# Evicting transposed weights on VectorE instead of ScalarE

**Profiler page.** The page is one execution under the profiler, slowest core; times in us unless marked ns, Lnnn a source line. Parts: engine busy times, 40 slices in busy tenths (PEclk is TensorE's granted clock), DMA queues, the critical chain, the costliest instruction groups (busy, mean ns, idle before and its releaser), DMA issues.

```text
span 3367.1 us, 40428 instructions; the slowest of 8 cores (3351.5 to 3367.1 us)
## 1 busy us (share of the span) xinstructions
PE 2850.1 (85%) x16601; PEld 1445.6 (43%) x16601; DVE 236.7 (7%) x513; ACT 831.4 (25%) x950; POOL 243.4 (7%) x460
## 2 busy tenths in 40 slices
PE   5773588889999999999999729989999999999990
PEld 4662344444444444444444314434444444444440
DVE  1112211100000000000000032220000000000002
ACT  4552333322222222222222223320000000000012
POOL 2220011100000000000000000000000000000000
PEclk9985799999999999999999959999999999999995
DMA  8994455556566656666656432322222222222212
GB/s 111 145 135 99 97 110 113 101 114 124 125 125 125 125 115 122 123 124 125 125 120 125 119 105 95 107 88 75 75 75 76 75 75 75 75 75 75 75 57 94
DMA packets 89169, 347.15 MB, mean 103 GB/s; under 512 B 10904, under 2 KB 10976, under 8 KB 70560
## 3 DMA queue, kind: packets, MB, share of 16 engines
q0 software_dynamic: 64800, 218.73, 35.2%
q10 hardware_dynamic: 14976, 92.28, 6.6%
q1 hardware_dynamic: 9216, 33.56, 2.8%
HBM read 361.83 MB, written 109.05 MB: 140 GB/s over the span
## 4 chain that ended last, share of the span: by engine, by line
PE 76%; ACT 6%; DMA 4%; issue 3%; DVE 3%; SPq 0%; ACTq 0%; DVEq 0%; POOLq 0%
PE PA L602 30%; PE PB L602 30%; PE PT L566 4%; PE PA L506 3%; PE PA L514 3%; PE PB L514 3%; PE PB L506 3%; ACT WTB L577 2%; DMA X1R<-x 2%; ACT WTB L473 1%; DMA X1R<-x1s 1%; ACT TS L338 1%; DVE X1F L367 1%; DVE X1F L674 1%; DVE X1F L399 1%
## 5 line engine op out<-in xcount | busy, mean ns | idle before, releaser
L602 PE MATMUL PA<-HB,WTB 128*128 128x512 bf16 x2560 | 569.0, 382 | 13.2 <-DMA WTB<-h1t 6.7
L602 PE MATMUL PB<-HB,WTB 128*128 128x512 bf16 x2560 | 564.0, 380 | 0.0
L602 PE MATMUL PA<-GB,WTB 128*128 128x512 bf16 x2048 | 451.9, 380 | 6.4 <-DMA WTB<-h2t 6.4
L602 PE MATMUL PB<-GB,WTB 128*128 128x512 bf16 x2048 | 449.9, 379 | 0.0
L602 PEld LDWEIGHTS PA<-HB,WTB 128*128 128x128 bf16 x2560 | 250.4, 99 | 311.4 <-issue 23.0
L602 PEld LDWEIGHTS PB<-HB,WTB 128*128 128x128 bf16 x2560 | 249.4, 98 | 293.7 <-issue 2.2
L577 ACT COPY WTB<-PT 128x1024 bf16<-128x1024 bf16 x288 | 282.5, 1013 | 219.4 <-PE PT L566 215.3
L602 PEld LDWEIGHTS PA<-GB,WTB 128*128 128x128 bf16 x2048 | 199.5, 98 | 242.3 <-issue 9.7
L602 PEld LDWEIGHTS PB<-GB,WTB 128*128 128x128 bf16 x2048 | 198.9, 98 | 234.3
L566 PE MATMUL PT<-IDB,WSB 128*128 128x128 bf16 x2304 | 164.4, 219 | 105.2 <-ACT WTB L577 100.2
L566 PEld LDWEIGHTS PT<-IDB,WSB 128*128 128x128 bf16 x2304 | 142.2, 98 | 150.3 <-issue 117.0
(11 more groups left out here) (116 smaller groups left out, 1364.2 us busy)
## 6 DMA issues: line engine op xcount, KB each, us to landing
WSB<-h POOLq DMA_DIRECT2D x128, 512.0 KB, 6.7
XB<-x POOLq DMA_DIRECT2D x128, 256.0 KB, 5.9
h1t<-WTB ACTq DMA_DIRECT2D x32, 1024.0 KB, 8.5
h2t<-WTB ACTq DMA_DIRECT2D x32, 1024.0 KB, 8.8
WTB<-h1t POOLq DMA_DIRECT2D x32, 1024.0 KB, 5.1
WTB<-h2t POOLq DMA_DIRECT2D x32, 1024.0 KB, 5.1
WSB<-w POOLq DMA_DIRECT2D x64, 256.0 KB, 5.3
wt<-WTB ACTq DMA_DIRECT2D x32, 512.0 KB, 5.7
```

The costliest lines, as they stand in the source:

```text
L602: first=first, last=last, src_buf=src_buf: fi(t.matmul(PP[rp][:, g_i * 512:(g_i + 1) * 512], WTB[:, so * H + b * 1024 + j * 128: so * H + ...
```

**Timings so far.**

| what | before |
|---|---|
| time, median of 3 runs | 3370.25 us (3367.09 to 3489.59) |
| the profiled execution's own time | 3368.71 us |
| span of the slowest core in it | 3367.1 us |
| TensorE matmul busy | 2850.1 us (85%) |
| ScalarE busy | 831.4 us (25%) |
| VectorE busy | 236.7 us (7%) |
| mean granted TensorE clock, cores | 0.947 to 0.950 |

**Task.**

```python
x = L0_attn_x                                   # (1, 16384, 1024)
# linear attention over all tokens, D = 64, then layernorm
x = _layernorm(x + _L0_attn_ref(x, wq, wk, wv, wo))
def _tlin(x, w, s):
    return jnp.einsum('bsi,oi->bso', x, w) * s
h = silu(_tlin(x, w1_w, w1_s)) * _tlin(x, w2_w, w2_s)      # 1024 -> 4096
h = gelu(_tlin(h, h1_w, h1_s), approximate=False)          # 4096 -> 4096
h = gelu(_tlin(h, h2_w, h2_s), approximate=False)          # 4096 -> 4096
y = _layernorm(x + _tlin(h, w3_w, w3_s))                   # 4096 -> 1024
```

**Change tried.** In the big stages the copy from PSUM to WTB is issued on VectorE instead of ScalarE, and all waits that concern it go by VectorE's semaphore. The store to DRAM stays in ScalarE's queue. At a handoff between stages VectorE and GpSimd now also wait for all stores to DRAM issued so far (`w0`, `w1`).

```diff
@@ light_handoff
         w('s', 'w0', C['w0'])
         w('s', 'w1', C['w1'])
+        w('v', 'w0', C['w0'])
+        w('v', 'w1', C['w1'])
         w('g', 't', pe_gate)
+        w('g', 'w0', C['w0'])
+        w('g', 'w1', C['w1'])
@@ emit_big_stage, emit_tp
                 if b >= 2:
-                    w('t', 's', wte[(oc, b - 2)])
+                    w('t', 'v', wte[(oc, b - 2)])
                 elif oc >= 1:
-                    w('t', 's', wte[(oc - 1, b + 2)])
+                    w('t', 'v', wte[(oc - 1, b + 2)])
...
                 wtp[(oc, b)] = inc('t')
-                w('s', 't', wtp[(oc, b)])
+                w('v', 't', wtp[(oc, b)])
                 if oc >= 2:
-                    w('s', 't', mmv[(oc - 2, b)])
+                    w('v', 't', mmv[(oc - 2, b)])
                     if b == 0:
-                        w('s', f'w{so}', cw[oc - 2])
-                em('s', lambda s, so=so, b=b: s.copy(
+                        w('v', f'w{so}', cw[oc - 2])
+                em('v', lambda v, so=so, b=b: v.tensor_copy(
                     WTB[:, so * H + b * 1024: so * H + (b + 1) * 1024],
-                    PT[b % 2][:, 0:1024]).then_inc(SS, 1))
-                wte[(oc, b)] = inc('s')
+                    PT[b % 2][:, 0:1024]).then_inc(SV, 1))
+                wte[(oc, b)] = inc('v')
                 if b == 3:
-                    w('s', 's', wte[(oc, 3)])
+                    w('s', 'v', wte[(oc, 3)])
                     em('s', lambda s, oc=oc, so=so, cache=cache: s.dma_start(
@@ emit_mm
                 if h == 0:
-                    w('t', 's', wte[(oc, b)])
+                    w('t', 'v', wte[(oc, b)])
```

**Forecast.** TensorE was taken to set the pace, waiting for evictions. Gains of 69 to 31 us less about 15 us at handoffs gave -54 us (short copy) to -16 us (long); the forecast was 3325 us, range 3300 to 3358 us.

**Effect.** The kernel now needs 1.6% less time.

| | before | after |
|---|---|---|
| median of 10 runs each | 3380.63 us (from 3367.09) | 3319.49 us (from 3312.67) |
| ratio of undisturbed runs | 1 | 0.9839, 95% interval 0.9818 to 0.986 |
| median core span in the profile, die 0 / die 1 | 3359.6 / 3359.2 us | 3306.6 / 3306.2 us |
| VectorE busy, slowest core | 236.7 us | 429.3 us |
| ScalarE busy, slowest core | 831.4 us | 556.0 us |

The ratio is 54 us of 3370.25 us (3370.25 x 0.0161). In each series some runs had one die at a lower granted clock; the ratios leave them out, the medians do not.

The account below looks back on a forecast made before the run.

Parts of the forecast that it names:

- The wait stands behind the Gelu: In the three long stages, a chunk's first eviction queues on ScalarE behind the previous chunk's Gelu; 72 waits of about 1.39 us.
- TensorE sets the pace, with no slack: In the first half's three long stages TensorE sets the pace, idling 100.2 us ahead of transposes for their eviction.
- Only the first eviction of four counts: In each of 72 chunks the late first eviction delays the third transpose group, about 1.39 us each.
- The copy's length: Length of the eviction on VectorE, bounded by 0.69 us and 1.22 us; the prediction leaned to the short copy.
- the short bound: Eviction on VectorE takes 0.69 us, as a cast of this size from SBUF does.
- The wait that stays: TensorE's remaining wait per chunk, 0.70 + d + 0.1 - 1.06, d being the copy's length: 0.43 to 0.96 us.
- the short copy: Eviction of 0.69 us on VectorE, leaving 0.43 us of wait per chunk; 72 chunks gain 69 us.
- The handoffs: GpSimd's first loads of a stage wait for the last cache store; TensorE idles about 15 us more over three handoffs.
- the forecast's sum with the short copy: Gain of 69 us in the three long stages less about 15 us at the handoffs: -54 us.

**Why the prediction was right.**

The prediction of 3325 us, 45 us under the first median of the kernel before, held; 3319.49 us was measured, and the ratio of 0.9839 is 54 us. **The cause is the end of a chunk's first eviction.** With ScalarE's queue reordered alone, so that the Gelu ran behind the next chunk's first two evictions, TensorE's idle time ahead of the transposes that an eviction ends fell from 100.2 to 67.3 us. With the first of the four evictions moved to VectorE, where the copy is shorter, it fell to 46.3 us. So about 33 us came from not standing behind the Gelu, and about 21 us from VectorE's copy, 0.69 us in place of 1.01. In the changed kernel it is 43.8 us, but of 69 waits in place of 72; the other three are ended by loads there.

- **The wait stands behind the Gelu: right.** The trace showed the eviction starting as the Gelu ended, and a reordering with every eviction left on ScalarE gained a third of the idle time. In the traces ScalarE ran its instructions in the order in which they were issued: before, the Gelu and then the copies; in the reordered queue two copies from 1259.19 and then the Gelu at 1261.00. The Trainium skill, PSUM — Partial Sum Buffer, section "Engine vs sequencer instructions", calls ScalarE's queue strict FIFO; the traces agree.
- **TensorE sets the pace, with no slack: right.** With the first eviction done twice, so that it ended 0.61 us later, the idle time rose by 41.5 us and the length of the three stages by 41.4 us, and the ratio came to 0.9967.
- **Only the first eviction of four counts: implied, and right.** With that one alone moved to VectorE the ratio was 0.9813 (0.9767 to 0.986), the whole gain within the intervals. That ScalarE became 275 us less busy (831.4 to 556.0) explains nothing.
- **The copy's length: the short bound held.** The bounds were 0.69 us (a cast of this size out of SBUF) and 1.22 us (an operation on 4-byte data out of PSUM); the copy took 0.689 us. The Trainium skill, VectorE: DVE Perf Modes, section "The perf-mode tier table", lets a copy with a PSUM operand run at up to twice the plain rate; this agrees with 0.689 us beside 1.224 us, though the two rows are of different operations.
- **The wait that stays was sized too small.** 0.43 us was forecast for the short copy, and 0.64 us measured. The step that failed is the eviction's start: 0.70 us after its transposes start was taken from the fourth group of the kernel before, while the first eviction started 0.86 us after them. The hop from the copy's end to the next transposes was put at 0.1 us, without a row for it, and measured 0.14 us. With both the forecast's own sum comes out: 0.86 + 0.69 + 0.14 - 1.06 = 0.63 us. So the gain was about 54 us of idle time (100.2 to 46.3, 72 waits each) and not 69.
- **The handoffs were sized too large.** About 15 us were forecast for the three handoffs at which GpSimd's loads now wait for the last store: some 3 at the first and 5 to 7 at each of the others. With the wait left out the stages were 4.7 us shorter, and the pause ahead of them 0.7 to 3.5 us shorter on the eight cores (median 1.9). So the first handoff was sized about right, and the other two cost at most 1.4 us of idle time each. The step that failed there took 8.8 us for a store, a median of stores with weight loads beside them, and 9.1 us of room for store and load, taken from within a chunk. The last stores of h1 and h2, which no weight load of their core ran beside, let the loads go after 4.4 to 5.7 us, and the room at a handoff, from the last copy to the next transposes, was 10.8 us in the kernel before.

The two errors of size have opposite signs and nearly cancel: 69 - 15 is 54 us, and 54 less some 7 (4.7 and 1.9) is 47 us, beside 54 us measured (47 to 61 by the interval). That the forecast's sum with the short copy, 54 us, is just what was measured is luck; the forecast of 3325 us itself stands 9 us above that sum. Between 47 and 54 us a few microseconds stay open: about 2 of them lie behind the last transposes (from their start to the end of the span 1457.8 us before and 1455.6 us after, medians of the cores), and no run told what they are.

**What to carry to other kernels.**

When an engine in the critical loop waits for a short copy, look at what stands ahead of that copy in its engine's queue: moving or reordering the one copy that is waited for is worth what it ends sooner by, and the others may stay where they are. Here one of four evictions carried the whole gain, and the order of ScalarE's queue alone gave about 33 of 54 us. A wait that makes a load follow a store is priced by the store with nothing beside it, by the room that is there at that very place, and by the pause at the engine that needs the load, not by the median landing time of a busy stretch.

**What the runs showed of the hardware.**

- A 128x1024 bf16 copy out of PSUM took 0.689 us on VectorE and 1.01 us on ScalarE; two in a row on VectorE took 1.29 us.
- The 1 MB store at the end of h1 released its waiters 4.38 us after its issue with no weight load of its core beside it, and the stores at the ends of h1 and h2 did so after 4.4 to 5.7 us on the eight cores; the median of these stores landed after 8.1 us in the same run.
- After a pause of 4.83 us at the first handoff, with a wait of 1.05 us more behind it, 16 matmuls of 128x512 took 6.06 us in place of 3.62 us. The granted clock of that stretch was 0.87 on average, between its two levels of 1.2 and 2.4 GHz. Without that pause, on the same core, it was 1.00. On another core of that same run, with the same idle times of 1.89 and 0.50 us ahead of them, the 16 matmuls took 4.91 us and the clock was 0.96, so the pause is not all of it; what else moves the clock there stays open.
- In the chunks shown the first eviction started 0.86 us after its transposes on VectorE and 0.81 us after them on ScalarE (with the Gelu behind it); the fourth 0.79 us after them on VectorE (1710.58 to 1711.37) and 0.70 us on ScalarE. At the start of h2 the first started 0.71 us after them on VectorE (1212.51 to 1213.22). So both the engine and the place in the chunk have a part in it; the reason was not looked for.
